# A depthwise convolution moved in part from the vector engines to TensorE: twelve chunks of the first FFN tile

## The chip, the cores and the metric

The kernel runs on the eight NeuronCores of one Trainium2 chip, as one program on each core with its own sequence of the batch and a copy of all weights; the cores exchange nothing. The metric is the device time of the slowest core in microseconds, and the time of a kernel is the median of its runs. A core has TensorE (PE in the profile), VectorE (DVE), ScalarE (ACT), GpSimd (POOL), SyncE (SP, which here issues DMAs) and 16 DMA engines.

## The reference

One layer: a gated recurrence with layer norms, then a quantized feed-forward block with a depthwise convolution over time. The change lies in the second half; cut to it, for x of 4096 tokens by 1024 on each core:

```
def act_quant(x): scale = 127.0 / clip(max(abs(x), axis=-1), 1e-05); return clip(round(x * scale), -128, 127) / scale
def weight_quant(w): scale = 1.0 / clip(mean(abs(w)), 1e-05); return clip(round(w * scale), -1, 1) / scale
h = bit_linear(layernorm(x), w1)                      # 1024 -> 4096 hidden channels
h = depthwise_conv1d(h.transpose(0, 2, 1), conv_w, conv_b)   # three taps over time, one set for each channel
h = silu(h.transpose(0, 2, 1))
x = x + layernorm(bit_linear(h, w2))                  # 4096 -> 1024
```

## The kernel before

The first part of the program (to about 324 us) is the recurrence with its norms; while it runs, w1 and part of w2 are rounded to their ternary form. The second part is the FFN. It takes 8 tiles of 512 tokens, and each tile 32 chunks of 128 hidden channels: chunk n of `NW` = 256 is channel block n % 32 of tile n // 32. A hidden chunk lies with its 128 channels on the partitions and 512 tokens along the row. `hp` holds 8 such chunks as they come from w1, each with two columns of the tile before at its front, and `h4` is a ring of 72 finished chunks.

One loop iteration n issues, on each engine in this order, work for several chunks at once:

- TensorE: `w1_mm` for chunk n + 2 (tile 0) or n (later tiles), eight matmuls of 128x512 (line 728); from n = 46 on also `w2_mm` (line 877), eight matmuls for each iteration.
- ScalarE: `tap1(n - 1)` (line 753, middle tap times `hp` into one of three buffers `bt`), for odd n `silu(n - 2)` over a pair of chunks (line 788), `evac(n)` (line 734, PSUM to `hp`), the square and scale passes of the norm of a later token group (lines 417 and 437), and one `sign` step of the rounding of w2 (line 547).
- VectorE: `conv0(n - 1)` (line 770, first tap and bias), `conv2(n - 1)` (line 776, third tap), `conv1(n - 1)` (line 781, adds `bt`), for even n two running extremes `minmax` of a pair (line 796), placed between them, and pieces of the norm (lines 413, 430 to 434, 442).
- GpSimd: `kw`, the first half of rounding w2 (line 540), the centring of a token group (line 408), small norm steps, and the copies of the halo columns (`restore`, line 742, and `save`, line 748).

Each engine runs its queue in the written order, and every wait is a semaphore. The rounding of w2 takes one step for each iteration of tile 0 up to about n = 26. From chunk 28 on `on_act(n)` puts `conv0` of odd chunks on ScalarE (line 766). The tile's quantization scale needs all its 32 chunks, so `w2_mm` for tile 0 begins only in tile 1; from then on TensorE has w1 and w2 work in turn.

In tile 0 w1 uses the four banks of `pF` (`bankW1`), since w2 does not need them yet; the two banks of `pO` are last used by `out_res` at n = 2 and again by w1 from chunk 32 on.

Of the kernel before, what the change touches and what calls it, by code (L numbers as in the profile page):

```python
# [9 lines left out]
BF16 = mybir.dt.bfloat16  # L10
F8 = mybir.dt.float8e4
AF = mybir.ActivationFunctionType
# [9 lines left out]
NG = 32  # L22
# [57 lines left out]
def build_program():  # L80
    nc = bass.Bass("TRN2", target_bir_lowering=False)
# [14 lines left out]
    q = Q()  # L96
# [6 lines left out]
    def sb(name, cols, dt):  # L103
        at = place[0]
        place[0] = at + (cols * size[dt] + 31) // 32 * 32
        return nc.alloc_sbuf_tensor_at(name, [128, cols], dt, offset=at)
# [62 lines left out]
    junkB = sb("junkB", D, BF16)  # L169
    hx = sb("hx", 64, F32)  # L170
    held = sb("held", 32 * 128, BF16)
    yev = [sb("yev%d" % k, D, F32) for k in range(2)]
    x2r = sb("x2r", D, F32)
    b_end = place[0]
    assert max(a_end, b_end) <= nc.sbuf_usable_end, (a_end, b_end, nc.sbuf_usable_end)
# [3 lines left out]
    with st_:  # L179
# [533 lines left out]
        def ring(n):  # L713
            return n % NH4
# [7 lines left out]
        def w1_mm(n):  # L722
            f, c = n // 32, n % 32
            xT = xqT[f % 2].ap().rearrange("p (g k t) -> p g k t", g=4, k=8)
            q.wait("t", a_t2[4 * f + 3], v_x2[NG - 1] if n in (32, 33) else
                   a_ev[n - 4] if 4 <= n < 32 else a_ev[n - 2] if n > 33 else None)
            for k in range(8):
                p_w1[n] = P(lambda e, k=k: e.matmul(  # L728
                    bankW1(n), w1q[:, HD * k + 128 * c:HD * k + 128 * (c + 1)],
                    xT[:, :, k, :], start=(k == 0), stop=(k == 7)),  # L730
                    inc=(k == 7))
# [7 lines left out]
        def restore(s):  # L739

            f, c, b = s // 8, 4 * (s % 8), 4 * (s % 2)
            g_re[s] = G(lambda e: e.tensor_copy(hp3[:, b:b + 4, 0:2], hs4[:, (f + 1) % 2, c:c + 4, :]),
                        *((v_stt[4 * s - 5], a_bt[4 * s - 5]) if s >= 2 else ()),
                        g_sv[s - 8] if f else g_z[0])

        def save(s):
            f, c, b = s // 8, 4 * (s % 8), 4 * (s % 2)
            g_sv[s] = G(lambda e: e.tensor_copy(hs4[:, f % 2, c:c + 4, :], hp3[:, b:b + 4, 512:514]),  # L748
                        g_re[s - 8] if f else None, a_ev[4 * s + 3])

        def tap1(n):
            c = n % 32
            a_bt[n] = A(lambda e: e.activation(bt[n % 3][:, :], hp3[:, n % 8, 1:513], AF.Identity,  # L753
                                               scale=cwt[:, 3 * c + 1:3 * c + 2]),
                        v_cv[n - 3] if n >= 3 else None, a_ev[n], g_re[n // 4])

        def on_act(n):

# [2 lines left out]
        def conv0(n):  # L761
            c, H_ = n % 32, h43[:, ring(n), :]
            old = n - NH4
            free = p_w2[32 * (old // 32) + 24 + (old % 32) // 4] if old >= 0 else None
            if on_act(n):
                v_ts[n] = A(lambda e: e.activation(  # L766
                    H_, hp3[:, n % 8, 0:512], AF.Identity, bias=cbt[:, c:c + 1],
                    scale=cwt[:, 3 * c:3 * c + 1]), free, g_re[n // 4], a_ev[n])
            else:
                v_ts[n] = V(lambda e: e.tensor_scalar(  # L770
                    H_, hp3[:, n % 8, 0:512], cwt[:, 3 * c:3 * c + 1], cbt[:, c:c + 1],
                    OP.mult, OP.add), free, g_re[n // 4], a_ev[n])
# [11 lines left out]
        def pair(n):  # L784
            return h4[:, 512 * ring(n - 1):512 * ring(n - 1) + 1024]

        def silu(n):
            a_si[n] = a_si[n - 1] = A(lambda e: e.activation(pair(n), pair(n), AF.Silu), v_cv[n])  # L788

        def minmax(n, which):  # L790
# [75 lines left out]
        def w2_mm(m):  # L866
            Gx, j = m // 8, m % 8
            f, g = group(Gx) // 4, group(Gx) % 4
            pb = pairW2[Gx % 2]
            q.wait("t", v_hxq[0] if Gx == HELD else v_q[8 * group(Gx) + j],  # L870
                   *(v_w2q[4 * j:4 * j + 4] if Gx == 1 else ()),
                   a_fa[Gx - 2] if Gx >= 3 and j == 0 else None)
            for c in range(4 * j, 4 * j + 4):
                hid = (held3[:, c, :] if Gx == HELD else
                       h43[:, ring(32 * f + c), 128 * g:128 * (g + 1)])
                for jj in range(2):
                    p_w2[m] = P(lambda e, c=c, jj=jj, hid=hid: e.matmul(  # L877
                        pb[:, 512 * jj:512 * (jj + 1)], hid,
                        w2q[:, D * c + 512 * jj:D * c + 512 * (jj + 1)],
                        start=(c == 0), stop=(c == 31)), inc=(c == 4 * j + 3 and jj == 1))  # L880
# [114 lines left out]
        for n in range(NW + 32 + LAG + 8):  # L995
            m = n - 32 - LAG
            f1, s1 = n // 32, n % 32
            if n < NW and n % 4 == 0:
                restore(n // 4)

            if n < 30:
                w1_mm(n + 2)
            elif 32 <= n < NW:
                w1_mm(n)

            if 1 <= n < 3:
                out_res(NG - 3 + n)
            if n < 3:
                store_x2(NG - 3 + n)
            if n < 2:  # L1010
                out_mm(NG - 2 + n)
            if n == 0:
                out_stats(NG - 2)
                out_chain(NG - 2)
            if s1 == 3 and 1 <= f1 <= NF:
                absmax_T(f1 - 1)
            if s1 == 4 and 1 <= f1 <= NF:
                bcast(f1 - 1)
            if 8 <= m < NW + 8:
                w2_mm(m)  # L1020

            if 0 <= n - 1 < NW:
                tap1(n - 1)
                if on_act(n - 1):
                    conv0(n - 1)
            if n % 2 == 1 and 0 <= n - 2 < NW:
                silu(n - 2)
            if n < NW:
                evac(n)

            gq, r = 4 + n // 8, n % 8
            if gq < NG:
                if r == 0:
                    ln3_center(gq, x2q[gq % 2], x2q[gq % 2])
                if r == 1:
                    ln3_sq(gq, x2q[gq % 2], junkB)
                    ln3_max(gq, x2q[gq % 2])
                if r == 2:
                    ln3_chain(gq)
                if r == 3:  # L1040
                    ln3_fin(gq)
                    quant_k(gq, x2q[gq % 2])
                if r == 4:
                    quant_x(gq, x2q[gq % 2], xqmB)
                    load_x2q(gq + 2)
                if r == 5:
                    turn_x(gq, xqT[gq // 4 % 2][:, D * (gq % 4):D * (gq % 4 + 1)], xqmB,
                           *((p_w1[32 * (gq // 4 - 2) + 31],) if gq >= 8 else d_x2[NG - 2:NG]))

            cv = n - 1 if 0 <= n - 1 < NW else None  # L1050
            mq = m + 1 if 0 <= m + 1 < NW else None
            mx = n - 3 if n % 2 == 0 and 0 <= n - 3 < NW else None
            if mq is not None:
                quant_mul(mq)
            if cv is not None and not on_act(cv):
                conv0(cv)
            if mx is not None:
                minmax(mx, 0)
            if mq is not None:
                quant_rnd(mq)  # L1060
            if cv is not None:
                conv2(cv)
            if mx is not None:
                minmax(mx, 1)
            if cv is not None:
                conv1(cv)
            if n == 1:
                out_stats(NG - 1)
                out_chain(NG - 1)
            if s1 == 2 and 1 <= f1 <= NF:  # L1070
                absmax_comb(f1 - 1)
            if s1 == 3 and 1 <= f1 <= NF:
                scales(f1 - 1)
                if f1 == 1:
                    hold_scale()
            next(work, None)
            if n == 31:
                q.wait("v", v_w2q[31], *kw_free, *d_x2[NG - 5:NG])
                q.wait("a", *d_x2[NG - 5:NG])
                q.wait("sy", *done_a, v_x2[NG - 1], p_o[NG - 1])  # L1080
            if n == 32:
                load_x2(1)

            if n < NW and n % 4 == 3:
                save(n // 4)

            if m >= 16 and m % 8 == 0 and m // 8 - 1 < NG:
                fin_stats(m // 8 - 1)
                fin_chain(m // 8 - 1)
            if m >= 18 and m % 8 == 2 and (m - 10) // 8 < NG:  # L1090
                fin_apply((m - 10) // 8)
            if m >= 19 and m % 8 == 3 and (m - 11) // 8 < NG:
                fin_store((m - 11) // 8)
                load_x2((m - 11) // 8 + 1)
            if n >= NW:
                next(last, None)
# [76 lines left out]
```

How the kernel before makes its waits and increments, by code:

```python
    def wait(self, en, *toks):  # L47
        for s, v in self.fresh(en, toks):
            self.q[en].append(lambda e, S, s=s, v=v: e.wait_ge(S[s], v))
# [1 line left out]
    def op(self, en, f, *toks, inc=True, attach=True):  # L51
        need = self.fresh(en, toks)
        on = need.pop() if need and attach and en != "t" else None
        for s, v in need:
            self.q[en].append(lambda e, S, s=s, v=v: e.wait_ge(S[s], v))
        sem = self.OWN[en] if inc else None
        if inc:
            self.cnt[sem] = self.cnt.get(sem, 0) + 1
        def emit(e, S):
            i = f(e)
            if on:
                i = i.wait_op(S[on[0]], on[1], "sem-ge")
            if sem:
                i.then_inc(S[sem], 1)
        self.q[en].append(emit)
        return (sem, self.cnt[sem]) if inc else None
# [1 line left out]
    def dma(self, en, out, in_, sem, *toks, turn=False):  # L69
        self.wait(en, *toks, (sem, self.cnt.get(sem, 0)))
        self.cnt[sem] = self.cnt.get(sem, 0) + 16
        kind = {"transpose": True} if turn else {}
        self.q[en].append(lambda e, S: e.dma_start(out=out, in_=in_, **kind).then_inc(S[sem], 16))
        return (sem, self.cnt[sem])
```

## Time and profile before

| | |
|---|---|
| median of 3 runs | 1293.35 us (1292.61 to 1295.97) |
| profiled execution | 1298.81 us, span 1297.2 us on its slowest core, core 1 |
| spans of the eight cores | 1288.8 to 1297.2 us |
| PE busy | 1145.6 us, 88% |
| DVE busy | 1069.1 us, 82% |
| ACT busy | 912.2 us, 70% |
| POOL busy | 413.1 us, 32% |
| first evacuation of tile 0, of tile 1 | 323.71 us, 426.51 us |
| first w2 matmul | 467.41 us |

The profiled execution lies 5.5 us above the median of the runs, and its own time is 1.6 us more than its span. Tile 0 takes about 103 us of the span, the change touches nothing outside it, and a share of busy time over the whole span says little on it: the views have to be read by stretch.

### The profile page before, as it was taken

How to read it: one execution, taken by the hardware profiler on the slowest of the kernel's cores; microseconds unless marked ns; L12 is line 12 of the kernel's file. 1: busy time of each engine (PE TensorE's matmuls, PEld its weight loads, DVE VectorE, ACT ScalarE, POOL GpSimd, SP SyncE). 2: the span in 40 equal slices, each digit the busy share in tenths (PEclk: the TensorE clock that was granted, in tenths of full speed). 3: DMA queues.
4: the chain of work that ended last, by engine and by line, in shares of the span. 5: the costliest groups of instructions: out<-in, count | busy, mean ns of one | idle time of the engine just before them, and what ended most of it. 6: DMA issues, size and time to landing. Idle time of an engine off the chain costs nothing.

```text
span 1297.2 us, 17964 instructions; the slowest of 8 cores (1288.8 to 1297.2 us)
## 1 busy us (share of the span) xinstructions
PE 1145.6 (88%) x5896; PEld 583.9 (45%) x5896; DVE 1069.1 (82%) x2187; ACT 912.2 (70%) x1217; POOL 413.1 (32%) x647
## 2 busy tenths in 40 slices
PE   0378799988665789999999999999999999999997
PEld 0256667765222334444444444444444444444443
DVE  0268889986998899999989998998999899878761
ACT  0798989998798787677767767777776776666101
POOL 1124222221774113334433334433333442212232
PEclk9987878888899899999999999999999999999899
DMA  9997579994763112221222211121221111000122
GB/s 204 317 327 228 173 243 308 317 312 160 248 188 113 39 25 79 56 61 58 71 77 61 78 58 57 57 90 58 77 62 57 57 58 58 33 34 33 65 66 81
DMA packets 69867, 153.79 MB, mean 119 GB/s; under 512 B 34448, under 2 KB 34448, under 8 KB 69520
## 3 DMA queue, kind: packets, MB, share of 16 engines
q1 hardware_dynamic: 69344, 150.03, 37.2%
q0 software_dynamic: 432, 2.62, 1.2%
q8 instruction: 48, 0.79, 0.2%
q14 instruction: 43, 0.35, 0.1%
HBM read 114.36 MB, written 33.55 MB: 114 GB/s over the span
## 4 chain that ended last, share of the span: by engine, by line
PE 67%; DVE 14%; ACT 8%; DMA 4%; issue 3%; SPq 2%; POOL 1%; DVEq 0%; POOLq 0%; ACTq 0%
PE pF L877 32%; PE pO L728 27%; DMA stg<-w1T 4%; PE pF L328 3%; SPq L73 2%; PE pO L374 2%; DVE h L776 2%; DVE h L781 1%; DVE xs L395 1%; DVE hsc L358 1%; ACT w2q L547 1%; ACT h L788 1%; POOL kw L540 1%; ACT kw L543 1%; ACT hp L734 1%
## 5 line engine op out<-in xcount | busy, mean ns | idle before, releaser
L877 PE MATMUL pF<-w2q,h 128*128 128x512 fp8e4 x1984 | 465.5, 380 | 0.7 <-DVE h L856 0.7
L728 PE MATMUL pO<-xqT,w1q 128*128 128x512 bf16 x1792 | 426.9, 382 | 13.6 <-ACT hp L734 8.6
L877 PEld LDWEIGHTS pF<-w2q,h 128*128 128x128 bf16 x1984 | 194.2, 98 | 233.3 <-issue 4.3
L728 PEld LDWEIGHTS pO<-xqT,w1q 128*128 128x128 fp8e4 x1792 | 175.4, 98 | 229.8 <-issue 23.4
L734 ACT ACTIVATE hp<-pO 128x512 bf16<-128x512 f32 x224 | 133.3, 595 | 158.6 <-PE pO L728 158.6
L776 DVE SCALAR_TENSOR_TENSOR h<-hp,cwt,h 128x512 bf16<-128x512 bf16 x256 | 198.0, 774 | 36.3 <-ACT h L766 35.7
L753 ACT ACTIVATE bt<-hp,cwt 128x512 bf16<-128x512 bf16 x256 | 183.9, 718 | 7.0
L788 ACT ACTIVATE h<-h 128x1024 bf16<-128x1024 bf16 x128 | 134.6, 1051 | 60.1 <-DVE h L781 59.5
L849 DVE TENSOR_TENSOR h<-h,bc 128x512 bf16<-128x512 bf16 x256 | 143.9, 562 | 0.0
L781 DVE TENSOR_TENSOR h<-h,bt 128x512 bf16<-128x512 bf16 x256 | 131.2, 512 | 15.0 <-ACT bt L753 1.7
L908 POOL TENSOR_SCALAR sm<-sm 128x1 f32<-128x1 f32 x32 | 16.7, 521 | 357.4 <-DVE sm L900 357.4
L728 PE MATMUL pF<-xqT,w1q 128*128 128x512 bf16 x256 | 67.1, 414 | 33.0 <-ACT hp L734 29.2
L766 ACT ACTIVATE h<-hp,cbt,cwt 128x512 bf16<-128x512 bf16 x114 | 91.2, 800 | 0.0
L796 DVE TENSOR_TENSOR accP<-accP,h 128x1024 bf16<-128x1024 bf16 x120 | 86.3, 719 | 0.1
L918 ACT ACTIVATE yev<-pF,sm 128x1024 f32<-128x1024 f32 x31 | 37.2, 1201 | 67.8 <-POOL sm L913 67.8
L796 DVE TENSOR_TENSOR accN<-accN,h 128x1024 bf16<-128x1024 bf16 x120 | 84.4, 704 | 0.0
L921 POOL TENSOR_TENSOR yev<-yev,x2r 128x1024 f32<-128x1024 f32 x31 | 73.1, 2358 | 30.7 <-ACT yev L918 30.7
L328 PE MATMUL pF<-selh,wsoT_b 128*128 128x256 bf16 x512 | 73.5, 314 | 4.3 <-ACT selh L321 4.3
L748 POOL COPY hs<-hp 128x8 bf16<-128x8 bf16 x64 | 16.8, 263 | 175.3 <-ACT hp L734 175.3
L856 DVE TENSOR_SCALAR h<-h 128x512 bf16<-128x512 bf16 x248 | 71.0, 286 | 1.2
L287 PE MATMUL pT<-identb,xn 128*128 128x128 bf16 x256 | 24.6, 253 | 53.1 <-ACT xn L280 52.0
L310 PE MATMUL pF<-xinT,wselT_b 128*128 128x256 bf16 x512 | 66.5, 295 | 0.0
(149 smaller groups left out, 1527.6 us busy)
## 6 DMA issues: line engine op xcount, KB each, us to landing
stg<-w1T SPq DMA_DIRECT2D x40, 512.0 KB, 10.7
xs<-x SPq DMA_DIRECT2D x32, 512.0 KB, 8.3
stg<-w2T SPq DMA_DIRECT2D x32, 512.0 KB, 7.5
x2c<-xs SPq DMA_DIRECT2D x32, 512.0 KB, 8.5
stgC<-w2T SPq DMA_DIRECT2D x32, 512.0 KB, 5.2
x2r<-x2c SPq DMA_DIRECT2D x31, 512.0 KB
out<-yev SPq DMA_DIRECT2D x30, 512.0 KB, 2.9
x2q<-x2c SPq DMA_DIRECT2D x28, 512.0 KB, 3.7
```

What stands on the lines that cost most here:

```text
L328: t = P(lambda e, gi_=gi_, m=m, k=k: e.matmul(pF[:, at + 256 * gi_:at + 256 * (gi_ + 1)], wsoT[:, 1024 * k + 128 * m:1024 * k + 128 * (m + ...
L728: p_w1[n] = P(lambda e, k=k: e.matmul(bankW1(n), w1q[:, HD * k + 128 * c:HD * k + 128 * (c + 1)], xT[:, :, k, :], start=(k == 0), stop=(k ...
L734: a_ev[n] = A(lambda e: e.activation(hp3[:, n % 8, 2:514], bankW1(n), AF.Identity), *((v_stt[n - 8], a_bt[n - 8], g_sv[n // 4 - 2]) if n > ...
L753: a_bt[n] = A(lambda e: e.activation(bt[n % 3][:, :], hp3[:, n % 8, 1:513], AF.Identity, scale=cwt[:, 3 * c + 1:3 * c + 2]), v_cv[n - 3] i ...
L766: v_ts[n] = A(lambda e: e.activation(H_, hp3[:, n % 8, 0:512], AF.Identity, bias=cbt[:, c:c + 1], scale=cwt[:, 3 * c:3 * c + 1]), free, g_ ...
L776: v_stt[n] = V(lambda e: e.scalar_tensor_tensor(H_, hp3[:, n % 8, 2:514], cwt[:, 3 * c + 2:3 * c + 3], H_, OP.mult, OP.add), v_ts[n])
L781: v_cv[n] = V(lambda e: e.tensor_tensor(H_, H_, bt[n % 3][:, :], OP.add), v_stt[n], a_bt[n])
L788: a_si[n] = a_si[n - 1] = A(lambda e: e.activation(pair(n), pair(n), AF.Silu), v_cv[n])
L796: t = V(lambda e: e.tensor_tensor(acc[:, :], acc[:, :], pair(n), o), mm_tok[which], a_si[n])
L849: q_tok[m] = V(lambda e: e.tensor_tensor(piece(m), piece(m), bc2[f % 2][:, 128 * g:128 * (g + 1)].unsqueeze(1).to_broadcast([128, 4, 128]) ...
L877: p_w2[m] = P(lambda e, c=c, jj=jj, hid=hid: e.matmul(pb[:, 512 * jj:512 * (jj + 1)], hid, w2q[:, D * c + 512 * jj:D * c + 512 * (jj + 1)] ...
L921: g_fo[Gx] = G(lambda e: e.tensor_tensor(Y[:, :], Y[:, :], X2[:, 0:D], OP.add), *x2_ld[Gx], a_fa[Gx])
```

## The change

For the twelve odd chunks 5, 7, ..., 27 of tile 0 the three taps are no longer applied by ScalarE and VectorE. VectorE builds six 128x128 diagonal matrices for the chunk (one instruction, 768 elements a partition: the identity times the taps, of which each is split into a bf16 and a bf16 remainder), and TensorE multiplies them with three shifted views of the chunk in `hp`, six matmuls of 128x512 summed in a bank of `pO`. Silu then reads that bank, adding the bias, and writes `h4`; since the pair of chunks no longer lies in one place, silu is two instructions of 512. Two small instructions at n = 2 split the taps. The diagonal buffers `dg` lie where `yev` lies, which is first written much later. Even chunks, and all other chunks, keep their path.

```diff
+        def on_pe(n):
+            return 4 < n < 28 and n % 2 == 1
...
+        def split_taps():
+            t = V(lambda e: e.tensor_copy(cwp2[:, :, 0], cwt[:, :]), p_o[NG - 1])
+            v_cwp[0] = V(lambda e: e.tensor_tensor(cwp2[:, :, 1], cwt[:, :], cwp2[:, :, 0],
+                                                   OP.subtract), t)
...
+        def diagonals(n):
+            d = n // 2 % 4
+            v_dg[n] = V(lambda e: e.tensor_tensor(
+                dg[d][:, :].rearrange("p (s t) -> p s t", s=6),
+                identb[:, :].unsqueeze(1).to_broadcast([128, 6, 128]),
+                cwp[:, 6 * n:6 * n + 6].unsqueeze(2).to_broadcast([128, 6, 128]), OP.mult),
+                v_cwp[0], p_cv[n - 8] if n - 8 > 4 else p_o[NG - 1])
...
+        def conv_pe(n):
+            q.wait("t", v_dg[n], a_ev[n], g_re[n // 4], a_si[n - 4] if n - 4 > 4 else v_x2[NG - 1])
+            for j in range(6):
+                p_cv[n] = P(lambda e, j=j: e.matmul(
+                    bank_cv(n), dg[n // 2 % 4][:, 128 * j:128 * j + 128],
+                    hp3[:, n % 8, j // 2:j // 2 + 512], start=(j == 0), stop=(j == 5)), inc=(j == 5))
+            v_stt[n] = a_bt[n] = v_cv[n] = p_cv[n]
...
         def silu(n):
+            if on_pe(n):
+                H_ = h43[:, ring(n - 1), :]
+                A(lambda e: e.activation(H_, H_, AF.Silu), v_cv[n - 1])
+                a_si[n] = a_si[n - 1] = A(lambda e: e.activation(
+                    h43[:, ring(n), :], bank_cv(n), AF.Silu, bias=cbt[:, n:n + 1]), p_cv[n])
+                return
...
+            if on_pe(n - 1):
+                conv_pe(n - 1)
+            if 0 <= n - 1 < NW and not on_pe(n - 1):
                 tap1(n - 1)
...
+            if n == 2:
+                split_taps()
+            if on_pe(n + 1):
+                diagonals(n + 1)
```

`w1_mm` of chunks 32 and 33 waits for the silu of chunks 25 and 27, `restore` also for the chunk before the one it waited for, and `tap1` for the last earlier user of its `bt` buffer that is not on TensorE.

In the instruction order the three places are these. VectorE, iterations 7 and 8 (chunks 6 and 7), before:

```order
L770 TENSOR_SCALAR h_111<-hp,cwt,cbt 128x512
L776 SCALAR_TENSOR_TENSOR h_111<-hp,cwt,h_111 128x512
L781 TENSOR_TENSOR h_111<-h_111,bt_115 128x512
L770 TENSOR_SCALAR h_111<-hp,cwt,cbt 128x512
L796 TENSOR_TENSOR accP<-accP,h_111 128x1024
L776 SCALAR_TENSOR_TENSOR h_111<-hp,cwt,h_111 128x512
L796 TENSOR_TENSOR accN<-accN,h_111 128x1024
L781 TENSOR_TENSOR h_111<-h_111,bt_116 128x512
```

and with the change (line 815 was 770, 821 was 776, 826 was 781, 847 was 796; the diagonals are of chunk 9):

```order
L815 TENSOR_SCALAR h_111<-hp,cwt,cbt 128x512
L821 SCALAR_TENSOR_TENSOR h_111<-hp,cwt,h_111 128x512
L826 TENSOR_TENSOR h_111<-h_111,bt_115 128x512
L775 TENSOR_TENSOR dg_132<-identb,cwp 128x768
L847 TENSOR_TENSOR accP<-accP,h_111 128x1024
L847 TENSOR_TENSOR accN<-accN,h_111 128x1024
```

Three instructions of the odd chunk are gone, and one of 768 elements stands in their place. ScalarE, iterations 6 and 7 (chunks 4 to 7), before:

```order
L753 ACTIVATE bt_117<-hp,cwt 128x512
L734 ACTIVATE hp<-pF 128x512
L547 ACTIVATE w2q<-kw_64,consts 128x1024
L753 ACTIVATE bt_115<-hp,cwt 128x512
L788 ACTIVATE h_111<-h_111 128x1024
L734 ACTIVATE hp<-pF 128x512
L547 ACTIVATE w2q<-kw_63,consts 128x1024
```

and with the change (741 was 734, 552 was 547, 798 was 753):

```order
L741 ACTIVATE hp<-pF 128x512
L552 ACTIVATE w2q<-kw_64,consts 128x1024
L798 ACTIVATE bt_115<-hp,cwt 128x512
L835 ACTIVATE h_111<-h_111 128x512
L836 ACTIVATE h_111<-pO,cbt 128x512
L741 ACTIVATE hp<-pF 128x512
L552 ACTIVATE w2q<-kw_63,consts 128x1024
```

The tap of the odd chunk is gone, and the silu over 1024 is split in two. TensorE, which before had the 224 w1 matmuls of tile 0 in one row, now has after the first 40 of them (735 was 728):

```order
L735 MATMUL pF<-xqT_56,w1q 128x512 x40
L788 MATMUL pO<-hp,dg_134 128x512 x6
L735 MATMUL pF<-xqT_56,w1q 128x512 x16
L788 MATMUL pO<-hp,dg_135 128x512 x6
L735 MATMUL pF<-xqT_56,w1q 128x512 x16
L788 MATMUL pO<-hp,dg_132 128x512 x6
```

The six matmuls of a chunk stand behind the w1 matmuls of the chunk three further on, and once for every 16 of these.

## Rows read from the trace of the kernel before

**Rows 1.** The page, its first line.

```profile
span 1297.2 us, 17964 instructions; the slowest of 8 cores (1288.8 to 1297.2 us)
```

**Rows 2.** Windows: busy us (x) of PE, PEld, DVE, ACT, POOL; PE clock, DMA share, GB/s.

```profile
324.00:345.00 21.00, 14.34 (x54) 5.42 (x52) 18.10 (x30) 15.63 (x22) 13.25 (x17) 0.84 0.80 266
...
374.00:400.00 26.00, 15.09 (x64) 5.67 (x64) 24.90 (x41) 23.23 (x31) 19.07 (x16) 1.00 0.67 204
...
421.00:467.00 46.00, 32.90 (x132) 13.02 (x132) 41.39 (x93) 35.93 (x53) 7.57 (x14) 0.91 0.16 41
467.00:1200.00 733.00, 731.03 (x3420) 333.97 (x3421) 658.03 (x1418) 523.84 (x723) 236.91 (x324) 1.00 0.20 59
```

**Rows 3.** Waits between 344.2 and 416.1 us: total, times, longest.

```profile
ACT h L788 <- DVE h L781: 6.3, 5, 1.9
...
DVE xqmB L442 <- ACT x2q L437: 2.3, 3, 1.5
```

**Rows 4.** Timeline of ScalarE: start us, us, instruction, idle before it.

```profile
374.54 1.06 ACT L788 ACTIVATE h<-h 128x1024 bf16<-128x1024 bf16 x1 [0.98 <-DVE h L781]
375.50 0.58 ACT L734 ACTIVATE hp<-pF 128x512 bf16<-128x512 f32 x1
375.98 1.14 ACT L547 ACTIVATE w2q<-kw,consts 128x1024 fp8e4<-128x1024 f32 x1
377.02 0.71 ACT L753 ACTIVATE bt<-hp,cwt 128x512 bf16<-128x512 bf16 x1
377.63 0.58 ACT L734 ACTIVATE hp<-pF 128x512 bf16<-128x512 f32 x1
...
381.12 1.06 ACT L788 ACTIVATE h<-h 128x1024 bf16<-128x1024 bf16 x1 [1.26 <-DVE h L781]
...
400.01 1.06 ACT L788 ACTIVATE h<-h 128x1024 bf16<-128x1024 bf16 x1 [0.97 <-DVE h L781]
```

**Rows 5.** Timeline of VectorE, in the same columns.

```profile
383.78 0.41 DVE L770 TENSOR_SCALAR h<-hp,cwt,cbt 128x512 bf16<-128x512 bf16 x1
384.10 0.69 DVE L796 TENSOR_TENSOR accP<-accP,h 128x1024 bf16<-128x1024 bf16 x1
384.71 0.74 DVE L776 SCALAR_TENSOR_TENSOR h<-hp,cwt,h 128x512 bf16<-128x512 bf16 x1
385.38 0.68 DVE L796 TENSOR_TENSOR accN<-accN,h 128x1024 bf16<-128x1024 bf16 x1
385.98 0.41 DVE L781 TENSOR_TENSOR h<-h,bt 128x512 bf16<-128x512 bf16 x1
386.31 0.20 DVE L430 TENSOR_SCALAR sm<-sm 128x1 f32<-128x1 f32 x1
...
406.48 1.21 DVE L413 TENSOR_REDUCE sm<-x2q 128x1 f32<-128x1024 f32 x1
```

**Rows 6.** Groups by form between 374.5 and 400 us: count, busy us, mean ns.

```profile
L540 POOL TENSOR_SCALAR kw<-stgC,wcons,consts 128x1024 f32<-128x1024 f32 x9 | 17.8, 1984 | 4.7 <-ACT w2q L547 4.7
...
L776 DVE SCALAR_TENSOR_TENSOR h<-hp,cwt,h 128x512 bf16<-128x512 bf16 x8 | 7.6, 950 | 0.1
L770 DVE TENSOR_SCALAR h<-hp,cwt,cbt 128x512 bf16<-128x512 bf16 x9 | 6.1, 673 | 0.0
...
L796 DVE TENSOR_TENSOR accP<-accP,h 128x1024 bf16<-128x1024 bf16 x4 | 4.4, 1107 | 0.0
...
L796 DVE TENSOR_TENSOR accN<-accN,h 128x1024 bf16<-128x1024 bf16 x4 | 3.6, 891 | 0.0
```

**Rows 7.** Instructions on two lines: ns minimum, median and maximum over the program.

```profile
L770 DVE TENSOR_SCALAR h<-hp,cwt,cbt x142: 397/407/1216, 329.0 to 1198.0; 128x512 bf16<-128x512 bf16 x142
...
L540 POOL TENSOR_SCALAR kw<-stgC,wcons,consts x26: 1189/1872/3129, 327.8 to 405.7; 128x1024 f32<-128x1024 f32 x26
```

**Rows 8.** Timeline of TensorE: start us, us, instructions, idle before them.

```profile
372.06 1.89 PE L728 MATMUL pF<-xqT,w1q 128*128 128x512 bf16 x8 [0.24 <-ACT hp L734]
...
401.69 5.30 PE L728 MATMUL pF<-xqT,w1q 128*128 128x512 bf16 x16 [2.28 <-ACT hp L734]
```

More of the change, by code:

```diff
@@ L171, in build_program @@
     held = sb("held", 32 * 128, BF16)
+    cwp = sb("cwp", 192, BF16)
+    yev_at = place[0]
     yev = [sb("yev%d" % k, D, F32) for k in range(2)]
+    dg = [nc.alloc_sbuf_tensor_at("dg%d" % k, [128, 768], BF16, offset=yev_at + 1536 * k)
+          for k in range(4)]
     x2r = sb("x2r", D, F32)
@@ L724, in w1_mm @@
             xT = xqT[f % 2].ap().rearrange("p (g k t) -> p g k t", g=4, k=8)
+            if n in (32, 33):
+                q.wait("t", a_si[25], a_si[27])
             q.wait("t", a_t2[4 * f + 3], v_x2[NG - 1] if n in (32, 33) else
@@ L742, in restore @@
             g_re[s] = G(lambda e: e.tensor_copy(hp3[:, b:b + 4, 0:2], hs4[:, (f + 1) % 2, c:c + 4, :]),
-                        *((v_stt[4 * s - 5], a_bt[4 * s - 5]) if s >= 2 else ()),
+                        *((v_stt[4 * s - 5], a_bt[4 * s - 5], v_stt[4 * s - 6], a_bt[4 * s - 6])
+                          if s >= 2 else ()),
                         g_sv[s - 8] if f else g_z[0])
@@ L749, in save, with bank_cv @@
                         g_re[s - 8] if f else None, a_ev[4 * s + 3])
+        def on_pe(n):
+            return 4 < n < 28 and n % 2 == 1
+        p_cv, v_dg = Z(NW), Z(NW)
+        cwp2 = cwp.ap().rearrange("p (j s) -> p j s", s=2)
+        def split_taps():
+            t = V(lambda e: e.tensor_copy(cwp2[:, :, 0], cwt[:, :]), p_o[NG - 1])
+            v_cwp[0] = V(lambda e: e.tensor_tensor(cwp2[:, :, 1], cwt[:, :], cwp2[:, :, 0],
+                                                   OP.subtract), t)
+        v_cwp = [None]
+        def diagonals(n):
[5 more added lines that the diff above has]
+                v_cwp[0], p_cv[n - 8] if n - 8 > 4 else p_o[NG - 1])
+        def bank_cv(n):
+            return pO[:, 512 * (n // 2 % 2):512 * (n // 2 % 2) + 512]
+        def conv_pe(n):
[5 more added lines that the diff above has]
+            v_stt[n] = a_bt[n] = v_cv[n] = p_cv[n]
         def tap1(n):
             c = n % 32
+            used = n - 3
+            while on_pe(used):
+                used -= 3
             a_bt[n] = A(lambda e: e.activation(bt[n % 3][:, :], hp3[:, n % 8, 1:513], AF.Identity,
                                                scale=cwt[:, 3 * c + 1:3 * c + 2]),
-                        v_cv[n - 3] if n >= 3 else None, a_ev[n], g_re[n // 4])
+                        v_cv[used] if used >= 0 else None, a_ev[n], g_re[n // 4])
         def on_act(n):
@@ L1020, in build_program @@
                 w2_mm(m)
-            if 0 <= n - 1 < NW:
+            if on_pe(n - 1):
+                conv_pe(n - 1)
+            if 0 <= n - 1 < NW and not on_pe(n - 1):
                 tap1(n - 1)
@@ L1048, in build_program @@
                            *((p_w1[32 * (gq // 4 - 2) + 31],) if gq >= 8 else d_x2[NG - 2:NG]))
-            cv = n - 1 if 0 <= n - 1 < NW else None
+            cv = n - 1 if 0 <= n - 1 < NW and not on_pe(n - 1) else None
             mq = m + 1 if 0 <= m + 1 < NW else None
```

## Prediction

> **What bounds the kernel now.** I read the windows by stage first, since the change lies in one stage. From 467 us to 1200 us TensorE is busy for 731.03 of 733 us: there the kernel is TensorE's, and nothing done before 467 us can change how long it lasts, only when it begins. In tile 0 it is the other way round: between 374 and 400 us TensorE is busy for 15.09 of 26 us, VectorE for 24.90 and ScalarE for 23.23 [rows 2]. So time won in tile 0 comes through to the end, microsecond for microsecond, and TensorE has some 11 us in 26 to spare there.
>
> The question is which of the two vector engines sets tile 0's pace. The waits say: both, nearly. ScalarE waits for VectorE 6.3 us in 72, always silu for `conv1`; VectorE waits for ScalarE 2.3 us, always for the norm's scale pass [rows 3]. The timeline gives the period. Silu starts at 374.54 and, eight chunks later, at 400.01: 25.47 us for eight chunks, or 6.37 us a pair [rows 4]. In it ScalarE waits 1.26 and 0.97 us for `conv1` [rows 4]: 23.24 us is its own work, 25.47 - 2.23. VectorE idles about 0.5 us for each token group (2.3 us in 3 waits is 0.77 at most [rows 3]; I take 0.5), so it needs 25.0 us. VectorE is the slower by 1.7 us in 25, and how much of its load goes decides first.
>
> A part of VectorE's 25.0 us is no work of its own. Alone, `conv0` takes 0.41 us, `minmax` 0.69 and `conv2` 0.74 [rows 5]; in the period their means are 0.67, 1.11 and 0.89, and 0.95 [rows 6]. The excess is 9 x 0.26 + 4 x 0.42 + 4 x 0.20 + 8 x 0.21 = 6.5 us, or 5.9 without the ninth `conv0`, whose start lies at the period's end. GpSimd's `kw` is stretched at the same time, from 1.19 us at its shortest [rows 7] to a mean of 1.98 over nine [rows 6]. The two engines take turns at something. So eight `kw` and one centring in a period cost VectorE 5.9 us.
>
> **The change part by part.** All costs are from start to start, since an engine begins the next instruction before the one before it has ended in the rows.
>
> VectorE, removed for each replaced pair: the odd chunk's `conv0` (384.10 - 383.78 = 0.32), `conv2` (385.38 - 384.71 = 0.67) and `conv1` (386.31 - 385.98 = 0.33) [rows 5], together 1.32 us. Added: one product of 768 elements with a broadcast operand. No row shows that form. Its bounds: if two elements go at a time as in `minmax` (1024 in 0.61 us, 384.71 - 384.10), 768 take 0.61 x 0.75 = 0.46, say 0.48 us. If one goes at a time as in the reduction (1024 in 1.21 us from start to end) or in `conv2` (512 in 0.67), 768 take 0.67 + 256 x 1.05 ns = 0.94 by the second and about 0.87 by the first. I take 0.87: the operand of the taps is one element read 128 times, which can't come two to a word. The Trainium skill has a rule on this that speaks against the change ("VectorE: DVE Perf Modes", "Mode 2×_1P"): two 16-bit elements a cycle need a step of plus or minus one on every operand, because one 32-bit read has to fetch both. The tap operand has a step of 0, so by that page it is the slow form, and VectorE keeps 0.87 of the 1.32 us; without the rule one could hope for 0.48. No run here shows that form yet.
>
> VectorE's period is then 25.0 - 4 x 1.32 + 4 x 0.87 = 23.2 us, with the 5.9 us of collisions kept whole: they belong to GpSimd's nine instructions, and these remain.
>
> ScalarE, for each replaced pair: removed `tap1`, 377.63 - 377.02 = 0.61, and the silu of 1024, 375.50 - 374.54 = 0.96. Added a silu of 512 from SBUF, as `tap1` 0.61, and one of 512 from PSUM, as `evac` (375.98 - 375.50) 0.48 [rows 4]. Net 0.61 + 0.96 - 0.61 - 0.48 = 0.48 us less. The period's own work is 23.24 - 4 x 0.48 = 21.3 us. That is under VectorE's 23.2, so ScalarE follows. Its tie to VectorE also loosens: the even chunk's `conv1` is issued two iterations ahead of its silu, before it was one for the odd chunk. I therefore let the larger of the two numbers set the pace, with no further coupling.
>
> TensorE: a pair costs 16 + 6 matmuls. At 733 / 3420 = 0.214 us each [rows 2] that is 4.7 us, under 5.8 us (23.2 / 4). The six stand in the queue behind w1's work for a chunk three further on, and wait for `diagonals`, issued two iterations earlier, and for the evacuation one iteration earlier. ScalarE asks for the sum only after another evacuation, a `sign`, and `tap1` and half a silu: 0.48 + 1.04 + 0.48 + 1.04 + 0.61 + 0.61 = 4.3 us after the evacuation started (durations of [rows 4], `sign` being 377.02 - 375.98), while six matmuls take 1.3 us. What stands behind them on TensorE, w1 for a chunk that is evacuated two iterations on, has the same slack. If that cover were gone, each replaced pair would add up to 1.3 us to ScalarE. Cost: nothing. `w1_mm(32)`'s new wait is for a silu three iterations old: nothing. `restore` waits for one more token, five chunks back: nothing.
>
> GpSimd is busy for 19.07 of 26 us [rows 2] with its durations stretched, so some 18.7 in 25.47, and that is no bound at 23.2. The new waits on `dg` buffers are eight chunks old.
>
> The split of the taps at n = 2 is two small instructions like the norm's at 0.20 us [rows 5], ahead of the `conv1` for which silu waits: 0.4 us lost.
>
> **Sum.** A pair takes 23.2 / 4 = 5.80 instead of 6.37 us: 0.57 us won. There are 12 pairs; the last ends as the rounding of w2 does, where VectorE is no longer full, so I count 11.75: 6.7 us. Less 0.4: 6.3 us. The profiled execution would go from 1298.81 us (span 1297.2 [rows 1]) to 1292.5; it lies 5.5 us above the median of the runs, and from 1293.35 the forecast is 1287.0 us.
>
> **The rivals.**
>
> ScalarE becomes the bound. If the product ran at 0.48 us, VectorE's period would be 25.0 - 5.3 + 1.9 = 21.6; the same would come if a VectorE with gaps met GpSimd less often, 1.9 us of the 5.9 falling away. Then the pace is 21.4 us or so, 1.0 us a pair, 12 - 0.4 - about 0.5 at the edges = 11 us: 1282.3 us. For it: GpSimd collides with a queue that has two instructions fewer a pair. Against: VectorE still has no gaps at 23.2. The Trainium skill ("SBUF — State Buffer", "Who interferes with whom") has the shared ports as an exclusive lock, held for a whole instruction, and a VectorE instruction with two SBUF inputs takes part; the product has two, so by that page the collisions stay. The trace agrees in that both engines' durations grow, 0.41 to 0.67 and 1.19 to 1.98 us.
>
> Little comes of it. A stretched instruction can be 0.81 us longer (`conv0` 1.216 against 0.41 [rows 7, 5]). If denser two-input work makes all nine GpSimd instructions cost that, collisions are 7.3 instead of 5.9 us and the period 24.6: 0.22 us a pair, 2.6 - 0.4 = 2.2 us, 1291.2 us. The same comes if the product takes 1.2 us. For it: the pairs of `minmax` and the product now stand together. Against: nine of nine never collide in the rows.
>
> Slower: TensorE at its low clock. The granted clock was 0.84 between 324 and 345 us and 1.00 between 374 and 400 [rows 2]; 0.84 means that part of the time it was at the lower of the levels 1.2 and 2.4 GHz. The rows of TensorE show one such group: 16 matmuls in 5.30 us against 8 in 1.89 [rows 8], so the slow eight took 3.4, 0.43 each. A pair at the low clock needs 22 x 0.43 = 9.4 us, 3.6 more than 5.8. Two such pairs among the twelve eat the gain; four make it 6.3 - 14.4 = 8 us slower, 1301 us. For it: TensorE's work in tile 0 comes in groups with gaps of 2.28 us ahead of them. Against: the clock was 1.00 with 15.09 us busy in 26, and the change adds work and shortens the gaps.
>
> **How the numbers follow.** VectorE's pace at 22.5 to 24.2 us: chance 0.50, 4 to 8.5 us won. ScalarE's pace: 0.20. Little: 0.20. Low clock or a stall in TensorE's ring: 0.10. A change of 0.3%, 3.9 us, is about what a measurement can tell. Faster takes the first two less a little, 0.69; same takes the third and the edges, 0.22; slower 0.09. The range goes down to 1281.5, ScalarE's bound with its edges, and up to 1292.5, little with half a microsecond more to lose; outside are the slow case and slivers.
>
> **What would show it.** The time from one silu after an x2q scale pass to that eight chunks later: 23.2 us forecast, 21.4 for ScalarE's pace, 24.6 for little. The product's duration: 0.95 us, or 0.56 if it runs two at a time. The first w1 matmul of tile 1 6.3 us earlier, and from there to the first w2 matmul and to the end the same distances as before. ScalarE's waits for VectorE before silu should be mostly gone if ScalarE leads, and moved to other instructions (`tap1` or silu from PSUM) if VectorE leads. The clock in tile 0 should be 0.9 or more. I am wrong if the product takes much over 1 us, if silu waits for the six matmuls, or if tile 1's start absorbs the gain: its first w1 matmul needs a transposed token group whose chain passes through ScalarE and VectorE in iterations 24 to 29, so it moves with them.

## The result, and the profile after

The changed kernel takes 1289.18 us in the median of its runs, the kernel before 1295.3 us in those beside them; the ratio is 0.9949 (95% interval 0.9932 to 0.9965), 6.6 us faster (4.5 to 8.8). The forecast was 6.3 us faster. Two executions of the changed kernel at 1325.67 and 1337.72 us, in which cores of one die showed a lower clock, are not in the ratio.

The page of the profiled execution (1289.85 us) begins so:

```profile
span 1288.2 us, 18098 instructions; the slowest of 8 cores (1278.8 to 1288.2 us)
## 1 busy us (share of the span) xinstructions
PE 1150.1 (89%) x5968; PEld 589.5 (46%) x5968; DVE 1064.7 (83%) x2165; ACT 907.2 (70%) x1217; POOL 414.8 (32%) x647
```

Totals hardly move: VectorE works 4.4 us less, TensorE 4.5 us more. The windows by stage say where that counts, in the columns of [rows 2]:

```profile
374.00:400.00 26.00, 20.53 (x93) 8.63 (x92) 25.41 (x35) 23.32 (x35) 19.22 (x16) 1.00 0.55 165
...
421.00:457.00 36.00, 24.53 (x107) 10.13 (x105) 32.77 (x78) 26.98 (x41) 5.46 (x11) 0.95 0.15 33
457.64:1200.00 742.36, 738.62 (x3450) 336.75 (x3450) 667.25 (x1433) 527.42 (x728) 240.32 (x327) 1.00 0.24 60
```

In 26 us of tile 0 TensorE now issues 93 matmuls instead of 64 [rows 2], at the same granted clock of 1.00. VectorE is as full as before, and does the work of more chunks. From 457.64 us on TensorE is full, 9.8 us sooner than before; 2.0 us of that is only an earlier start of tile 0 (321.69 instead of 323.71 us), which differs from core to core by as much as 8 us in either kernel.

The cleaner measure is on each core the time from one `junkB` pass (the norm's square, once in eight chunks) to the next. ScalarE's timeline on core 3, the slowest:

```profile
353.33 1.08 ACT L422 ACTIVATE junkB<-x2q 128x1024 bf16<-128x1024 f32 x1
...
372.43 0.72 ACT L798 ACTIVATE bt<-hp,cwt 128x512 bf16<-128x512 bf16 x1
374.47 0.63 ACT L835 ACTIVATE h<-h 128x512 bf16<-128x512 bf16 x1 [1.32 <-DVE h L826]
375.00 0.67 ACT L836 ACTIVATE h<-pO,cbt 128x512 bf16<-128x512 f32 x1
375.57 0.59 ACT L741 ACTIVATE hp<-pF 128x512 bf16<-128x512 f32 x1
376.05 1.05 ACT L422 ACTIVATE junkB<-x2q 128x1024 bf16<-128x1024 f32 x1
...
399.62 1.08 ACT L422 ACTIVATE junkB<-x2q 128x1024 bf16<-128x1024 f32 x1
```

The first period is 22.72 us, the second 23.57, where before both were 25.46 on every core. The other seven cores have 21.80 to 23.11 in the first and 23.11 or 23.12 in the second (23.57 once). Forecast were 23.2.

The waits change within the first period, at about 369 us. Between 345 and 369 us, then between 369 and 399 us:

```profile
PE pO L788 <- ACT hp L741: 1.9, 2, 1.1
```

```profile
PE pO L788 <- ACT hp L741: 4.9, 3, 2.1
...
ACT h L835 <- DVE h L826: 2.6, 2, 1.3
```

Up to 369 us ScalarE waits for nobody (no row of it stands in that answer) and leads; VectorE falls behind. From then on the slack of two iterations is used up, silu of the even chunk waits for VectorE twice (at 374.47 us, still in the first period, and at 381.61 us), and VectorE leads. Silu from PSUM (line 836) waits for TensorE in neither answer.

VectorE itself waits for nobody in either period, so its own pace can be read from one `sm<-x2q` reduction of the norm (also one in eight chunks) to the next:

```profile
352.83 1.21 DVE L418 TENSOR_REDUCE sm<-x2q 128x1 f32<-128x1024 f32 x1
...
377.27 1.21 DVE L418 TENSOR_REDUCE sm<-x2q 128x1 f32<-128x1024 f32 x1
...
399.82 1.21 DVE L418 TENSOR_REDUCE sm<-x2q 128x1 f32<-128x1024 f32 x1
```

That is 24.44 us and then 22.55 on this core. Six cores have 23.10 to 23.12 in the second stretch, and 23.11 to 23.60 in the first. The spread is collisions: in the 24.44 us ten instructions are longer than their shortest, by 7.3 us together, in the 22.55 us seven, by 5.4 us, and on the six cores in the second stretch eight, by 5.9 to 6.0 us.

The new instructions on the tiles `dg`, as ns minimum, median and maximum:

```profile
L788 PE MATMUL pO<-hp,dg x72: 376/378/380, 344.2 to 407.1; 128*128 128x512 bf16 x72
L775 DVE TENSOR_TENSOR dg<-identb,cwp x12: 946/949/951, 338.9 to 403.2; 128x768 bf16<-128x768 bf16 x12
```

The product takes 0.95 us, the one-at-a-time duration. "VectorE: DVE Perf Modes" of the Trainium skill ("Mode 2×_1P") lets two elements go at a time only where the step is plus or minus one. The operand of the taps has a step of 0, and the trace agrees. The 72 matmuls take 376 to 380 ns, as long as w1's, and none is longer; from 345 to 400 us the granted clock is 1.00. TensorE's timeline shows how little room they leave and what starts tile 1:

```profile
344.21 1.46 PE L788 MATMUL pO<-hp,dg 128*128 128x512 bf16 x6 [1.34 <-ACT hp L741]
345.51 3.62 PE L735 MATMUL pF<-xqT,w1q 128*128 128x512 bf16 x16
348.96 1.46 PE L788 MATMUL pO<-hp,dg 128*128 128x512 bf16 x6
350.26 3.62 PE L735 MATMUL pF<-xqT,w1q 128*128 128x512 bf16 x16
...
413.90 8.49 PE L735 MATMUL pO<-xqT,w1q 128*128 128x512 bf16 x32 [4.71 <-DMA xqT<-xqmB]
...
457.64 1.89 PE L928 MATMUL pF<-w2q,h 128*128 128x512 fp8e4 x8 [0.70 <-DVE h L907]
```

Tile 1 begins behind the transposing DMA as before, 92.2 us after the first evacuation of tile 0 where it was 97.6 us (5.4 us sooner; 6.3 were forecast), and the wait of 0.70 us before the first w2 matmul is the same.

### The profile page after: what moved, and what is told of

Its sections match the earlier page's. It is cut to its first block, busy times and chain, and to the rows that moved or that the text cites. A ratio compares the mean times of both kernels' runs of the same rounds, so it can differ in the third digit from the quotient of the medians.

```text
span 1288.2 us, 18098 instructions; the slowest of 8 cores (1278.8 to 1288.2 us)
## 1 busy us (share of the span) xinstructions
PE 1150.1 (89%) x5968; PEld 589.5 (46%) x5968; DVE 1064.7 (83%) x2165; ACT 907.2 (70%) x1217; POOL 414.8 (32%) x647
## 4 chain that ended last, share of the span: by engine, by line
PE 67%; DVE 16%; ACT 7%; DMA 4%; SPq 2%; issue 2%; POOL 0%; DVEq 0%; POOLq 0%; ACTq 0%
PE pF L928 33%; PE pO L735 27%; PE pF L333 4%; DMA stg<-w1T 4%; SPq L73 2%; PE pO L379 2%; DVE xs L400 1%; DVE h L821 1%; ACT w2q L552 1%; DVE hsc L363 1%; DVE h L826 1%; ACT junk L562 1%; ACT hp L741 1%; DVE accN L847 1%; DVE ysb L368 1%
## 5 line engine op out<-in xcount | busy, mean ns | idle before, releaser
L821 DVE SCALAR_TENSOR_TENSOR h<-hp,cwt,h 128x512 bf16<-128x512 bf16 x244 | 191.3, 784 | 36.1 <-ACT h L811 35.4
L798 ACT ACTIVATE bt<-hp,cwt 128x512 bf16<-128x512 bf16 x244 | 175.5, 719 | 7.0
L839 ACT ACTIVATE h<-h 128x1024 bf16<-128x1024 bf16 x116 | 121.9, 1051 | 53.9 <-DVE h L826 53.3
L847 DVE TENSOR_TENSOR accP<-accP,h 128x1024 bf16<-128x1024 bf16 x120 | 82.0, 684 | 0.2 <-ACT h L839 0.2
L735 PE MATMUL pF<-xqT,w1q 128*128 128x512 bf16 x256 | 62.1, 398 | 8.9 <-ACT hp L741 5.1
```

What stands on the lines that cost most here:

```text
L735: p_w1[n] = P(lambda e, k=k: e.matmul(bankW1(n), w1q[:, HD * k + 128 * c:HD * k + 128 * (c + 1)], xT[:, :, k, :], start=(k == 0), stop=(k ...
L821: v_stt[n] = V(lambda e: e.scalar_tensor_tensor(H_, hp3[:, n % 8, 2:514], cwt[:, 3 * c + 2:3 * c + 3], H_, OP.mult, OP.add), v_ts[n])
L847: t = V(lambda e: e.tensor_tensor(acc[:, :], acc[:, :], pair(n), o), mm_tok[which], a_si[n])
```

## Experiments

The runs test the prediction's theory, that VectorE's queue sets the pace of tile 0 and that GpSimd's instructions are part of its load. The rivals: ScalarE sets the pace, or waits between the two engines; TensorE's sum or clock limits; the stretched durations have nothing to do with GpSimd. Ratios are to the kernel before, run beside each. Periods are those of the slowest core of the profiled execution, where nothing else is said.

**Products alone.** All chunks keep their old path, and the twelve products are added.

```diff
-            return 4 < n < 28 and n % 2 == 1
+            return False
-            if on_pe(n + 1):
+            if 4 < n + 1 < 28 and n % 2 == 0:
                 diagonals(n + 1)
```

> The kernel before with the twelve products of 768 elements (and the split of the taps) added on VectorE, read by nobody; all chunks keep their old path. If VectorE's load sets the pace of tile 0, eight chunks go from 25.5 us to 25.0 + 4 x 0.87 = 28.5 us and the kernel gets 12 x 0.87 + 0.4 = 10.8 us slower, ratio 1.008. If ScalarE sets it and VectorE only looks full because GpSimd stretches it, most of the products hide: under 4 us slower. If the product's cost with collisions is 1.2 us, 15 us slower.

Measured: 1304.39 us, ratio 1.0082 (1.0064 to 1.0100), 10.6 us slower. ScalarE's timeline on its slowest core, and the tile `dg`:

```profile
354.21 1.05 ACT L422 ACTIVATE junkB<-x2q 128x1024 bf16<-128x1024 f32 x1
...
383.05 1.05 ACT L422 ACTIVATE junkB<-x2q 128x1024 bf16<-128x1024 f32 x1
...
L775 DVE TENSOR_TENSOR dg<-identb,cwp x12: 950/951/1793, 335.2 to 413.4; 128x768 bf16<-128x768 bf16 x12
```

The period is 28.84 us, 3.38 more than 25.46, so each of four products makes it 0.845 us longer; a product that meets nothing takes 0.87 us from start to start. Next to nothing of them hides: VectorE sets the pace of the kernel before. The maximum of 1.79 us is a product at 376.71 us, 0.84 us longer than the others, while GpSimd was busy without a gap.

**Four products.** Diagonals are built for the first four of the twelve chunks only; the other eight use these.

```diff
+            if n >= 13:
+                v_dg[n] = v_dg[n - 8]
+                return
             v_dg[n] = V(lambda e: e.tensor_tensor(
```

> The changed kernel with the diagonals built for chunks 5, 7, 9 and 11 only; the later eight chunks are multiplied with these, so their hidden values are those of other taps. If VectorE sets the pace of the changed kernel at 23.2 us for eight chunks, it falls to 19.7 from chunk 13 on and ScalarE's 21.4 takes over: 1.8 us less in each of two periods, 3.6 us faster than the changed kernel, ratio to the kernel before 0.992. If ScalarE already sets the pace of the changed kernel, no difference from it, 0.995.

Measured: 1282.27 us, ratio 0.9910 (0.9893 to 0.9928), 11.6 us faster than before. Its ScalarE:

```profile
349.57 1.08 ACT L422 ACTIVATE junkB<-x2q 128x1024 bf16<-128x1024 f32 x1
...
370.68 1.14 ACT L422 ACTIVATE junkB<-x2q 128x1024 bf16<-128x1024 f32 x1
...
391.80 1.19 ACT L422 ACTIVATE junkB<-x2q 128x1024 bf16<-128x1024 f32 x1
```

Periods of 21.11 and 21.12 us are ScalarE's own work, which the prediction put at 21.3. Seven of the eight cores have such a pair of periods to within 0.6 us (one had 23.67 us in the first). So the changed kernel is still bound by VectorE, and the products are what keeps it there.

**No kw, in the changed kernel and in the one before.** GpSimd's part of rounding w2 in tile 0 is left out, and ScalarE's sign reads the loaded w2.

```diff
+            if on == "g":
+                kw_free[r] = A(lambda e: e.activation(dst, src[:, :], AF.Sign, bias=nrc,
+                                                      saturate=False),
+                               kw_free[r], buf[3], v_mean[0], v_mean.get(1), *toks)
+                put(kw_free[r])
+                return kw_free[r]
             if on != "a":
```

> The changed kernel with GpSimd's half of rounding w2 in tile 0 left out: ScalarE's sign step reads the loaded w2 directly, so those columns of w2 are not rounded as they should be; ScalarE has the same number of instructions of the same size. If the eight kw of eight chunks cost VectorE about 5.2 us by collisions, VectorE falls from 23.2 to 18 us and ScalarE sets 21.4 us: 1.8 x 3 = 5 us faster than the changed kernel, ratio to before 0.991. VectorE's conv0, conv2 and minmax should fall to 0.41, 0.75 and 0.69 us each. If the stretched durations have another cause, the durations and the pace stay: 0.995.

> The kernel before with the same part left out. If the collisions cost VectorE 5.2 us in eight chunks, it falls from 25.0 to 19.8 us and ScalarE sets the pace at 23.3: 2.1 us in each of 3.2 periods, 6.5 us faster than before, ratio 0.995. If collisions are no cause: ratio 1.000. If waits between the two engines rather than loads set the pace, the period stays near 25 us although both have slack.

Measured: the changed kernel without `kw` 1283.51 us, ratio 0.9924 (0.9902 to 0.9945), 9.8 us faster than before; the kernel before without `kw` 1286.10 us, ratio 0.9948 (0.9931 to 0.9965), 6.7 us faster. ScalarE's timeline of the first, then of the second:

```profile
347.32 1.08 ACT L422 ACTIVATE junkB<-x2q 128x1024 bf16<-128x1024 f32 x1
...
368.43 1.13 ACT L422 ACTIVATE junkB<-x2q 128x1024 bf16<-128x1024 f32 x1
```

```profile
350.05 1.06 ACT L417 ACTIVATE junkB<-x2q 128x1024 bf16<-128x1024 f32 x1
...
373.04 1.08 ACT L417 ACTIVATE junkB<-x2q 128x1024 bf16<-128x1024 f32 x1
```

Periods of 21.11 and 22.99 us: both times ScalarE's own work, 21.3 and 23.2 by the prediction. By the two ratios the changed kernel gains 3.2 us from this, where 5 were expected, but the three times in its ratio lie between 1278.73 and 1283.78 us, and in the profiled one, the 1278.73, the first w2 matmul comes 6.5 us sooner after the first evacuation than in the changed kernel (medians of eight cores, 128.9 and 135.3 us). So the size of this gain is known only roughly; the periods are what the argument rests on. The groups of the kernel before without `kw`, between 350 and 392 us:

```profile
L782 DVE SCALAR_TENSOR_TENSOR h<-hp,cwt,h 128x512 bf16<-128x512 bf16 x16 | 12.0, 749 | 0.3
...
L776 DVE TENSOR_SCALAR h<-hp,cwt,cbt 128x512 bf16<-128x512 bf16 x15 | 6.1, 407 | 2.5 <-ACT hp L740 2.5
```

`conv2` and `conv0` fall from means of 950 and 673 ns [rows 6] to 749 and 407, and VectorE begins to wait. With GpSimd's instructions away the stretching is away, so it is GpSimd that caused it. How one engine holds up the other can't be seen in a trace: the 0.84 us by which a product grew is less than the shortest `kw` (1.19 us [rows 7]), so it may have waited out the rest of a GpSimd instruction, and no run shows whether it did.

**Six chunks.** The first six odd chunks only; the wait of `w1_mm` for the silu of chunks 25 and 27, no longer needed, is left out as well.

```diff
-            return 4 < n < 28 and n % 2 == 1
+            return 4 < n < 16 and n % 2 == 1
```

> The changed kernel with only the first six odd chunks, 5 to 15, convolved on TensorE. The account by VectorE's load gives half the gain less the split of the taps, 6 x 0.57 - 0.4 = 3.0 us, ratio to the kernel before 0.9977. The first eight-chunk period in the changed kernel was led by ScalarE at 21.8 to 22.7 us while VectorE fell behind; if that lead is kept, these six pairs give more than half, up to 6 x 0.9 - 0.4 = 5 us, and the pace after chunk 16 returns to 25.46. If VectorE's lag has to be worked off afterwards, the next period is longer than 25.46 us.

Measured: 1292.74 us, ratio 0.9986 (0.9975 to 0.9997), 1.8 us faster. ScalarE on its slowest core:

```profile
349.72 1.08 ACT L422 ACTIVATE junkB<-x2q 128x1024 bf16<-128x1024 f32 x1
...
371.52 1.06 ACT L422 ACTIVATE junkB<-x2q 128x1024 bf16<-128x1024 f32 x1
...
399.28 1.05 ACT L422 ACTIVATE junkB<-x2q 128x1024 bf16<-128x1024 f32 x1
```

21.80 us, then 27.76: on all eight cores a period of 21.5 to 22.7 us is followed by one of 26.3 to 27.8, over the 25.46 of before. That is the third of the expectation's cases: the lead that ScalarE had in the first is paid back when VectorE works off its lag. Tile 0 as a whole, from its first evacuation to that of tile 1, is 99.0 to 99.8 us long on the eight cores against 102.80, 3.0 to 3.8 less, where the account gave 3.0.

**Twelve matmuls.** Each group of six is issued twice, the second overwriting the first.

```diff
-            for j in range(6):
-                p_cv[n] = P(lambda e, j=j: e.matmul(
+            for i in range(12):
+                p_cv[n] = P(lambda e, j=i % 6: e.matmul(
...
-                    hp3[:, n % 8, j // 2:j // 2 + 512], start=(j == 0), stop=(j == 5)), inc=(j == 5))
+                    hp3[:, n % 8, j // 2:j // 2 + 512], start=(j == 0), stop=(j == 5)), inc=(i == 11))
```

> The changed kernel with each group of six matmuls issued twice, the second time overwriting the first, so TensorE has 28 matmuls a pair, 6.0 us. If TensorE's work for the convolution is hidden and only its sum counts, the pace goes from 5.8 to 6.0 us a pair: 2.4 us slower than the changed kernel at most, ratio to before 0.997. If the silu waits for the sum in the changed kernel already, each pair gets 1.3 us longer: 15 us slower, ratio 1.007. Eight-chunk periods of 24.0 against 28.3 us.

Measured: 1290.90 us, ratio 0.9966 (0.9955 to 0.9977), 4.4 us faster than before, so 2.2 us slower than the changed kernel by the two ratios. The waits between 340 and 412 us have a row that the changed kernel has not:

```profile
ACT h L836 <- PE pO L788: 5.3, 5, 1.2
```

The period is 24.19 us on all cores, 6.05 a pair, and 28 matmuls at 0.215 us are 6.02; between 350 and 400 us TensorE is busy for 50.00 of 50 us. Of all the kernels here only this one has TensorE setting the pace of tile 0. With six matmuls it stands at 4.7 of 5.8 us and costs nothing.

**One part.** The taps of the twelve chunks are only rounded to bf16, without the remainder (`split_taps` is one copy): products of 384 elements, three matmuls.

```diff
-                cwp[:, 6 * n:6 * n + 6].unsqueeze(2).to_broadcast([128, 6, 128]), OP.mult),
+                cwp[:, 3 * n:3 * n + 3].unsqueeze(2).to_broadcast([128, 3, 128]), OP.mult),
...
-            for j in range(6):
+            for j in range(3):
```

> The changed kernel with taps in one bf16 part: products of 384 elements and three matmuls a chunk; the taps of these twelve chunks lose their remainder. VectorE's product falls from 0.87 to 0.87 - 384 x 1.04 ns = 0.47 us, its load from 23.2 to 21.6 us for eight chunks, about ScalarE's 21.1: periods of 21.1 to 21.8 where the changed kernel has 23.1, some 3.5 us faster than it, ratio to before 0.992. If TensorE's matmuls or the granted clock had been the limit the gain would be larger; if ScalarE's, none.

Measured: 1281.73 us, ratio 0.9905 (0.9889 to 0.9920), 12.3 us faster than before. ScalarE, and the product:

```profile
350.85 1.08 ACT L422 ACTIVATE junkB<-x2q 128x1024 bf16<-128x1024 f32 x1
...
371.96 1.14 ACT L422 ACTIVATE junkB<-x2q 128x1024 bf16<-128x1024 f32 x1
...
L773 DVE TENSOR_TENSOR dg<-identb,cwp x12: 542/552/554, 336.8 to 395.7; 128x384 bf16<-128x384 bf16 x12
```

21.11 us: the pace of ScalarE again. The product's 0.55 against 0.95 us is 1.03 ns for each of the 384 elements fewer. Halving all twelve products does as much as leaving out eight of them (0.9910).

**One part, and tile 1.** The same, and also the odd chunks 33 to 43, whose sums go to two banks of `pF`.

```diff
-            return 4 < n < 28 and n % 2 == 1
+            return (4 < n < 28 or 32 < n < 44) and n % 2 == 1
...
+            pb = pO if n < 32 else pF
```

> As the run with one part, and also the odd chunks 33 to 43 of tile 1 go to TensorE, into two banks of pF that w2 does not need before n = 54. From 421 to 467 us VectorE was busy for 41.39 of 46 us and TensorE for 32.90. VectorE loses conv2 and conv1 (1.0 us) and gains a product of 0.47 a pair, ScalarE loses tap1 and conv0 (1.3 us): six pairs by 0.54 are 3.2 us faster than with one part alone, ratio to before 0.990. If the start of w2 is bound by the scale of tile 0 and the token group's transposes instead, no further gain.

Measured: 1277.04 us, ratio 0.9866 (0.9848 to 0.9883), 17.3 us faster than before: the fastest version here. From the first evacuation of tile 0 to the first w2 matmul it takes 125.6 to 126.2 us on the eight cores, the one-part kernel 129.6 to 131.7, the changed kernel 134.4 to 136.0 and the kernel before 143.6 to 144.7. Against one part alone that is 4.2 us in the medians of these distances and 5.0 by the two ratios, where 3.2 were expected; no run shows where the rest comes from. The windows of tile 1's start, with one part, then with tile 1 too:

```profile
412.00:455.00 43.00, 31.90 (x141) 13.38 (x140) 39.70 (x93) 33.65 (x49) 5.10 (x11) 0.96 0.17 37
```

```profile
412.00:455.00 43.00, 37.92 (x180) 17.10 (x179) 40.73 (x95) 30.13 (x49) 8.51 (x14) 1.00 0.15 38
```

## Why the prediction was right

The mechanism was right: VectorE's load sets the pace of tile 0 before and after, and falls to 23.1 us. That 6.6 us were measured where 6.3 were forecast is in part luck. Tile 0 and the start of tile 1 gave 8.4 us, more than the sum, and not all of it reached the end. The time itself, 1289.18 us, is 2.2 us above the forecast of 1287.0, mostly because the kernel before took 1295.3 us beside it and not 1293.35.

**TensorE full from the first w2 matmul on, and tile 0 not.** Right. From that matmul to the end a core takes 828.2 to 830.0 us before and 829.9 to 830.6 after. The last w1 matmul comes 732.0 to 732.1 us after the first w2 matmul in either kernel; what remains is 96.2 to 96.4 or 97.7 to 98.5 us. Before, four cores have the one and four the other; after, all have the longer. The run of the products alone has both again, so this is not the change's work alone, but in these two executions it takes about 1 us of what was won before it: 8.4 us between the medians of the eight cores to the first w2 matmul (143.7 to 135.3), 6.6 us (4.5 to 8.8) in the end.

**VectorE sets the pace, 25.0 us of its own.** Right, and shown from both sides: adding four products, 0.87 us each from start to start, adds 3.38 us, and taking `kw` away takes 2.47 us, down to ScalarE's own 22.99. The 25.0 rests on 0.5 us of idle time for each token group. The 2.3 us in three waits, from which it was taken, are 0.77 us on average and not at most (the longest is 1.5 [rows 3]), but VectorE's timeline has 0.50 us in that period on core 1 and 0.35 us in most periods of the others. With the products alone 0.29 us of it stays, which is most of what the measured 28.84 us lie above the 28.5 expected.

**Product of 0.87 us.** Right: 0.87 us from start to start in the timeline, 0.845 us by what four of them add to the period. At the 0.48 us of the other bound the rival with ScalarE's pace would have come, as the one-part kernel shows (its product of 384 elements takes 0.47 us start to start in the timeline, and its ratio is 0.9905 where that rival's 11 us would be 0.9915).

**Collisions stay.** Right: 5.9 us were counted, and in VectorE's second stretch they are 5.9 to 6.0 us on six cores and 5.4 on two; the stretch itself is 23.1 us, or 22.55 on the two, against 23.2. In the first stretch they are 5.9 to 7.3 us. The rival of fewer collisions did not come. They fell on other instructions than the product, which with its two inputs was the prediction's reason: no product of the changed kernel takes over 0.956 us on any core. With the products alone it can be stretched, to 1.79 or 1.80 us at most on every core; what decides which instruction it meets stays open. The growth of `conv0` from 0.41 to 0.67 us, which it named as agreeing, is of an instruction with one tile as its input.

**ScalarE's 21.3 us.** Right, 21.11 where nothing holds it. Two of its terms were off and cancel: silu of 512 from SBUF takes 0.53 us from start to start (375.00 - 374.47) and not 0.61, the one from PSUM 0.57 (375.57 - 375.00) and not 0.48.

**The larger of two loads sets the pace, with no further coupling.** Right for the second period, too coarse for the first: there ScalarE ran at 21.8 to 22.8 us on six cores while VectorE, at 23.5 to 24.5 us on these, used up two iterations of slack. In the run with six chunks this lead was paid back. In the changed kernel the end of the replaced chunks is also the end of `kw`, and there VectorE has room to work the lag off. Before, it had idle time there, the longest of it at chunk 28 on core 1:

```profile
415.54 0.75 DVE L442 TENSOR_SCALAR xqmB<-x2q,sm 128x1024 bf16<-128x1024 f32 x1 [1.48 <-ACT x2q L437]
```

With the change that wait is gone (the same instruction follows the one before it at 407.51 us on core 3). So part of the lead is kept, and tile 0 gives 7.3 to 9.2 us instead of the 6.7 less 0.4 of the sum. That this is the reason is only argued from the timelines; no run separates it. The prediction also looked for ScalarE's waits on `tap1` or on silu from PSUM if VectorE leads; they stayed on silu of the even chunk. GpSimd, for which the prediction saw no bound, came near to one while ScalarE led: it was busy for 28.29 of the 29 us from 345 to 374, before for 22.33, yet no engine waited for it.

**TensorE at no cost, the clock no matter.** Right. Silu waited for no sum with six matmuls and began to with twelve, and the clock was 1.00 between 345 and 400 us, where before it was 0.94 from 345 to 374. Only outside of that was it lower, 0.84 from 324 to 345 us as before and 0.92 from 400 to 421.

## What to carry to other kernels

When two engines are both near full, work out each one's period from start-to-start times and waits; the gain is then bounded by the other engine's period, here 21.1 us, and until it is reached every extra microsecond on the fuller one comes straight off. Look at what the helper work of a move costs on the engine that it relieves: here the products gave back two thirds of what the convolution had cost, and half-sized products nearly doubled the gain. And an engine in the background (here GpSimd at 32% over the span) can own a quarter of the fuller engine's load through collisions, which shows only as longer means than the minimum.

## What the runs showed of the hardware

ScalarE's recorded durations grow when it never waits, though its pace does not change: the square pass takes 1.08, 1.14 and 1.19 us in a row in the run with four products, with 21.1 us between them, and 1.05 us in the changed kernel at 376.05 us, where ScalarE had just waited. A longer mean on ScalarE is here no sign of a slower engine, while on VectorE it was.

GpSimd instructions over a row of 1024 (a `kw` takes 1.19 us at its shortest) made single instructions of a full VectorE up to some 0.85 us longer (with the products alone a `conv2` of 0.75 us took 1.60, a product of 0.95 us 1.79), and nine of them in a period cost it some 5.9 us. With eight of nine gone VectorE, which had needed 25.0 us for eight chunks, needed less than ScalarE's 22.99.

The part behind the last w1 matmul is on most cores either 96.3 or about 97.8 us long, with the change or without. What chooses between the two stays open; no run was made on it.
